# A joint GNN stage: accumulator copies moved on ScalarE, a kernel ring of ten slots, late squares on VectorE

## The chip, the cores and the metric

One core of a Trainium2 chip runs the whole kernel. Its engines work beside each other, each through its own list of instructions in order, and wait for each other by semaphores: TensorE (PE) multiplies, VectorE (DVE) and ScalarE (ACT) work element by element, GpSimd (POOL) does small powers, SyncE (SP) issues most DMAs; ScalarE issues some too. The metric is the device time of one execution in microseconds (us).

## The reference

Four graph layers follow each other on a table x of 4096 nodes by 128 features, with one adjacency matrix adj of 4096 x 4096. Each takes h = relu(layernorm(x)) and adds its result to x. Cut to what matters:

```
layer 0:  x += relu([h, adj @ h] @ W.T + b)
layer 1:  t  = h @ W + B
          S  = exp(-(1/r - 1/mu)^2 / (2 sigma^2))  where r = adj < 0.5, off the diagonal; else 0
          x += S @ t
layer 2:  attention: f1, f2 from a second input; logits = adj * (f1[:, None] + f2[None, :])
          x += softmax(leaky_relu(logits) masked by adj > 0) @ h
layer 3:  normalised adjacency, nearest neighbours, a second normalised product
```

Layer 0 needs adj @ h, and layer 1 needs S, which is made of adj alone. The table t of layer 1 needs layer 0's result, but S does not.

## The kernel before, in words

The kernel works on transposed blocks: a block is 512 output nodes (8 blocks), a chunk is 512 source nodes (8 chunks), so a block times a chunk is a tile of 128 x 2048 values. All of it is fp32.

**The joint first stage** does layers 0 and 1 together. For block b, TensorE goes through the eight chunks (`stream_chunk`, lines 387 and 392: first W0x, then four groups of matmuls a chunk) and sums adj @ h into PSUM bank 0. SP streams the chunks into four slots; a slot is free when TensorE has used it and VectorE has added it to the degree sums (`degree_adds`). Layer 1's tiles are called units (`UNITS`, 64 of them); a unit is one tile of S times its piece of table 1 (`kernel_unit`, line 405). From block 2 on, TensorE does six units beside each block, after chunks 0, 1, 3, 4, 6 and 7 (`BESIDE`); units 36 to 63 follow when the stream is over.

**Making a unit of S.** ScalarE loads the raw tile (ring of four). VectorE masks it (`mask`, line 1021; tiles on the diagonal have four small instructions more, line 1018). ScalarE takes Ln and Exp for 1/r (`inverse`, lines 720 and 722), one of the two squares it (VectorE at line 1026, ScalarE at line 727: even units VectorE, odd ones ScalarE, from unit 44 on three of four VectorE), and ScalarE takes the last Exp (`kernel`: line 732 behind VectorE's square, line 735 behind its own). ScalarE's order is inverse(k), then kernel(k-1). A unit lies in one of eight slots of the tile `work`; inverse(k) waits until TensorE has used unit k-8. VectorE's order is written out: behind the degree adds of a chunk in `BESIDE` comes unit(k), which is mask(k+2) and square(k), with k eight units ahead of TensorE's.

**Ending a block** goes through four engines, one block late: ScalarE copies bank 0 to yT (`copy_result0`, line 711), which frees the bank for the next block's line 387. In the next block, after chunk 0, TensorE sums the degrees of the last block (`degrees`, line 462); VectorE's first add of the block waits for that, since both use dsum. After chunk 1 TensorE turns yT (line 436), VectorE adds it to x and takes the row statistics, GpSimd makes the scale, ScalarE normalises the rows (`normal_rows`, line 690), TensorE turns these after chunk 5 (`turn_rows`, line 443), ScalarE copies them to yT (`copy_turned`, line 702), TensorE multiplies by W1 after chunk 7 (`next_table`, line 450), and VectorE writes table 1 (line 1008), which the next units need.

Where ScalarE does its three steps in its list is written by unit number: for block b the copy stands before inverse(6b+2), or before inverse(5) for block 0; the rows before inverse(6b+5), the turned copy before inverse(6b+6).

**When the stream is over**, the units of chunk 7 end the strips of layer 1 one after another. VectorE copies a strip's accumulator (line 1038), TensorE turns it (line 436), VectorE adds it to x and takes statistics (`end_block1`), GpSimd scales, ScalarE writes the rows for layer 2.

**Layer 2** follows row tile by row tile: ScalarE makes a penalty (line 763), VectorE the logits (lines 1098 to 1108) with the row of f2 in every partition (`f2_bc`, 128 x 4096), ScalarE the weights (line 767), TensorE turns and multiplies them (lines 529 and 537).

Of the kernel before, what the change touches and what calls it, by code (L numbers as in the profile page):

```python
# [42 lines left out]
RAWS = 4  # L43
PARTS = 8
WIDE = 6
AHEAD = 2
UNITS = ([(c, i) for c in range(NC - 1) for i in range(WIDE)] + [(c, WIDE) for c in range(NC - 1)]
         + [(NC - 1, i) for i in range(WIDE + 1)] + [(c, WIDE + 1) for c in range(NC)])
NU = len(UNITS)
LAST_OF = [max(k for k in range(NU) if UNITS[k][1] == i) for i in range(NB)]  # L50
BESIDE = {0: 0, 1: 1, 3: 2, 4: 3, 6: 4, 7: 5}
# [11 lines left out]
def gnn_kernel(nc, x_in, adj, adjT, w0T, b0, w1, b1, mu, sigma, inlT, wf, wf1, bf1, wf2, bf2,  # L63
# [7 lines left out]
    table4_dram = nc.dram_tensor("table4_plain", (N, P), F32, kind="Internal").ap()  # L71
    table4s_dram = nc.dram_tensor("table4_scaled", (N, P), F32, kind="Internal").ap()
    table4_rows = table4_dram.rearrange("(t p) d -> p t d", p=P)
    table4s_rows = table4s_dram.rearrange("(t p) d -> p t d", p=P)

    ctx = ExitStack()
    with ctx:
# [103 lines left out]
        def part_of(k):  # L181
            return Q[:, CW * (k % PARTS):CW * (k % PARTS + 1)]

# [3 lines left out]
        def squared_on_vector(k):  # L187
            return k % 2 == 0 if k < 44 else k % 4 != 3

# [12 lines left out]
        def block_cols(T, b):  # L202
# [5 lines left out]

        par_f, par_in, b32_in = (sem(n) for n in ("par_f", "par_in", "b32_in"))
        x_ld = [sem(f"x_ld{i}") for i in range(4)]  # L210
# [10 lines left out]
        s_h, s_turned, s_ht, s_gmm, s_g = (sem(n) for n in ("s_h", "s_turned", "s_ht", "s_gmm", "s_g"))  # L221
        wf_ok, s_vmm, s_v, f2_mm, f2_ok, f1_mm, f1_pick, f1_sum, f1_ok = (
            sem(n) for n in ("wf_ok", "s_vmm", "s_v", "f2_mm", "f2_ok", "f1_mm", "f1_pick", "f1_sum", "f1_ok"))

# [55 lines left out]
        def _(sp):  # L280
# [27 lines left out]
            for n in range(STREAMS, NB * NC):  # L308
                stream_slot_free(n - STREAMS)
                load_stream(n)  # L310

            def load_row(r):
                sp.dma_start(row_of(r), adj_v[:, r, :]).then_inc(row_in[r % RS], 16)

            for r in range(NT):
                if r < 2:
                    stream_slot_free(NB * NC - 4 + 2 * r)
                    stream_slot_free(NB * NC - 3 + 2 * r)
                elif r < RS:
                    sp.wait_ge(r_log, NU - 2 * (RS - 1 - r))  # L320
                else:
                    sp.wait_ge(p_turned, 4 * (r - RS + 1))
                load_row(r)
# [18 lines left out]
        def _(pe):  # L342
# [164 lines left out]
            for k in range(first_unit, NU):  # L507
                kernel_unit(k)
                if k == first_unit:
                    degrees(NB - 1)  # L510
                if k == first_unit + 1:
                    turn_result0(NB - 1)
                if k == first_unit + 7:
                    turn_rows(0, NB - 1)
                if k == first_unit + 9:
                    next_table(0, NB - 1, [(epi01, W1)])
                if k - 2 in LAST_OF[0:WIDE]:
                    turn_result1(LAST_OF.index(k - 2))
                if k == LAST_OF[WIDE] + 4:
                    turn_result1(WIDE)  # L520
# [119 lines left out]
        def _(act):  # L640
# [72 lines left out]
            def inverse(k):  # L713
                act.wait_ge(s_mask, k + 1)
                if k >= PARTS:
                    act.wait_ge(used[1], k - PARTS + 1)
                elif k == 4:
                    act.wait_ge(f1_mm, NB)
                    act.wait_ge(s_turned, NB)
                nc.scalar.activation(part_of(k), raw_of(k), ACT.Ln, bias=tiny_c).then_inc(r_log, 1)  # L720
                act.wait_ge(r_log, k + 1)
# [16 lines left out]
            for k in range(NU):  # L738
                for b in range(NB):
                    first = AHEAD + 3 if b == 0 else WIDE * (b + 1) - 4  # L740
                    if k == first:
                        copy_result0(b)
                    if k == max(first, WIDE * (b + 1) - 1):
                        normal_rows(0, b, stage, [(h_turned[0], b)])
                    if k == WIDE * (b + 1) + (2 if b == NB - 1 else 0):
                        copy_turned(0, b)
# [7 lines left out]
            def penalty(r):  # L754
                act.wait_ge(row_in[r % RS], 16 * (r // RS + 1))
                if r >= 2:
                    act.wait_ge(mx_ok, r - 1)
                elif r == 1:
                    act.wait_ge(used[1], NU - PARTS + 1)
                else:  # L760
                    act.wait_ge(g_ok[0], NB)
                    act.wait_ge(deg_mm, NB)
# [138 lines left out]
        def _(dve):  # L901
# [156 lines left out]
            dve.wait_ge(f1_sum, NB)  # L1058
            nc.vector.tensor_scalar(f1_col, f1_col, bf1_c, None, ALU.add).then_inc(f1_ok, 1)

            for b in range(1, NB):
                for c in range(NC):
# [8 lines left out]
                    if b >= AHEAD and c in BESIDE:  # L1071
                        unit((b - AHEAD) * WIDE + BESIDE[c] + PARTS)
                table1(b - 1)

            first_unit = (NB - AHEAD) * WIDE
            for k in range(first_unit, LAST_OF[WIDE - 1] + 3):
                if k + PARTS < NU:
                    unit(k + PARTS)
                if k == first_unit:
                    degree_out(NB - 1)  # L1080
                if k == first_unit + 1:
                    add_rows(0, NB - 1)
                    row_stats(0, NB - 1)
                if k == first_unit + 10:
                    table1(NB - 1)
# [37 lines left out]

            dve.wait_ge(f1_ok, 1)
            for r in range(NT):
# [222 lines left out]
```

## Time and profile before

| what | value |
| --- | --- |
| median of 3 runs | 1970.15 us (1970.13 to 1973.79) |
| the profiled execution | 1969.0 us, span 1967.3 us |
| PE busy | 1695.1 us (86%) |
| DVE busy | 1304.5 us (66%) |
| ACT busy | 1025.6 us (52%) |
| POOL busy | 300.4 us (15%) |

The span is what the trace covers, from its first instruction to its last; the execution's own time is 1.7 us longer. The busy shares are averages over stages with different limits: the joint first stage takes about the first 700 us, attention runs to about 1165 us, layer 3 fills the rest. A row of a timeline gives the start, the duration, the engine, the line and, in brackets, how long the engine had been idle and who ended that.

### The profile page before, as it was taken

What the parts mean: (1) busy time and instruction counts of PE and PEld (TensorE: products, weight loads), DVE (VectorE), ACT (ScalarE), POOL (GpSimd) and SP (SyncE); (2) the same over time, 40 slices, a digit from 0 to 9 for tenths busy, and PEclk for the clock granted to TensorE, in tenths of its full rate; (3) what the DMA queues carried; (4) which work ended last, traced back from release to release, by engine and by line L of the source; (5) the groups of instructions that cost most, each with busy time, mean ns of one, the idle gap of its engine ahead of it and who ended that gap; (6) DMA issues with size and microseconds to landing.
All of it is one profiled execution on the core that took longest, in us unless ns stands there. A gap on an engine that the chain in (4) does not pass through costs nothing.

```text
span 1967.3 us, 16305 instructions
## 1 busy us (share of the span) xinstructions
PE 1695.1 (86%) x5636; PEld 944.9 (48%) x5636; DVE 1304.5 (66%) x1252; ACT 1025.6 (52%) x816; POOL 300.4 (15%) x235
## 2 busy tenths in 40 slices
PE   4968889888983578788988889999989999989998
PEld 2523334433431247777877774444434444434443
DVE  4667667656776589999999941221259999943322
ACT  1557677757799678788888851000034445410000
POOL 1000000000020120111111113000000110137770
PEclk8989889988996789899989999999989999999999
DMA  9558577656755214334433438888800000059994
GB/s 302 182 184 287 209 257 256 224 205 226 284 157 165 76 72 171 134 136 170 165 146 140 166 138 268 297 274 281 279 16 0 11 0 11 11 189 352 362 363 152
DMA packets 158423, 359.95 MB, mean 183 GB/s; under 512 B 8464, under 2 KB 17552, under 8 KB 154272
## 3 DMA queue, kind: packets, MB, share of 16 engines
q1 hardware_dynamic: 112320, 274.74, 40.7%
q10 hardware_dynamic: 40176, 69.74, 10.2%
q0 software_dynamic: 5872, 14.75, 2.3%
q8 instruction: 32, 0.52, 0.1%
q14 instruction: 23, 0.19, 0.0%
HBM read 352.92 MB, written 6.29 MB: 183 GB/s over the span
## 4 chain that ended last, share of the span: by engine, by line
PE 50%; DVE 19%; ACT 15%; issue 14%; POOL 1%; DMA 1%; ACTq 1%; DVEq 0%; POOLq 0%
PE ps L418 21%; PE ps L392 10%; DVE work L1177 7%; PE ps L405 7%; ACT work L720 3%; PE ps L537 3%; PE ps L529 3%; DVE adj_ring L1101 3%; DVE adj_ring L1098 3%; ACT adj_ring L767 3%; DVE work L1179 2%; ACT work L722 2%; ACT work L732 2%; ACT work_small L763 1%; ACT work L777 1%
## 5 line engine op out<-in xcount | busy, mean ns | idle before, releaser
L615 PE MATMUL ps<-work 128*128 128x512 f32 x512 | 267.4, 604 | 10.7 <-ACT work L845 4.8
L405 PE MATMUL ps<-work,table_b 128*128 128x512 f32 x512 | 240.2, 618 | 22.4 <-DVE table_b L1008 22.4
L392 PE MATMUL ps<-adj_ring,table_a 128*128 128x512 f32 x512 | 238.9, 614 | 5.3 <-DMA adj_ring<-in_adjT 5.3
L418 PE MATMUL ps<-adj_ring,table_a 128*128 128x512 f32 x512 | 224.8, 600 | 7.0 <-ACT table_a L858 5.0
L537 PE MATMUL ps<-work,table_a 128*128 128x256 f32 x1024 | 227.9, 381 | 2.6 <-ACT table_a L690 2.6
L418 PE MATMUL ps<-adj_ring,table_b 128*128 128x512 f32 x512 | 223.5, 593 | 1.6 <-POOL work L1277 1.6
L529 PE MATMUL ps<-ident,adj_ring 128*128 128x128 f32 x1024 | 146.2, 304 | 80.6 <-ACT adj_ring L767 41.0
L537 PEld LDWEIGHTS ps<-work,table_a 128*128 128x128 f32 x1024 | 193.3, 191 | 28.4 <-ACT table_a L690 3.0
L845 ACT ACTIVATE work<-ps 128x2048 f32<-128x2048 f32 x64 | 119.6, 1877 | 159.2 <-DVE work L1179 111.1
L720 ACT ACTIVATE work<-adj_ring,columns 128x2048 f32<-128x2048 f32 x64 | 127.7, 1996 | 117.6 <-PE ps L405 117.6
L529 PEld LDWEIGHTS ps<-ident,adj_ring 128*128 128x128 f32 x1024 | 130.6, 157 | 96.4 <-ACT work L777 48.1
L405 PEld LDWEIGHTS ps<-work,table_b 128*128 128x128 f32 x512 | 100.8, 200 | 145.1 <-issue 145.1
L1247 POOL TENSOR_TENSOR small<-small,columns 128x4 f32<-128x4 f32 x16 | 56.1, 3503 | 743.5 <-DVE small L977 743.5
L392 PEld LDWEIGHTS ps<-adj_ring,table_a 128*128 128x128 f32 x512 | 99.9, 199 | 125.4 <-issue 118.0
L418 PEld LDWEIGHTS ps<-adj_ring,table_a 128*128 128x128 f32 x512 | 97.8, 192 | 128.8 <-issue 126.1
L418 PEld LDWEIGHTS ps<-adj_ring,table_b 128*128 128x128 f32 x512 | 95.9, 190 | 115.8 <-issue 115.8
L1177 DVE MAX8 work<-work 128x8 f32<-128x4096 f32 x32 | 141.1, 4410 | 15.4 <-ACT work L845 14.4
L615 PEld LDWEIGHTS ps<-work 128*128 128x128 f32 x512 | 97.0, 192 | 109.5 <-issue 85.8
L1021 DVE SCALAR_TENSOR_TENSOR adj_ring<-adj_ring 128x2048 f32<-128x2048 f32 x64 | 146.0, 2285 | 2.5 <-DMA adj_ring<-in_adjT 2.2
L1098 DVE SCALAR_TENSOR_TENSOR adj_ring<-f_bc,small,adj_ring 128x4096 f32<-128x4096 f32 x32 | 143.3, 4480 | 6.1 <-ACT work_small L763 6.1
L1026 DVE SCALAR_TENSOR_TENSOR work<-work,columns 128x2048 f32<-128x2048 f32 x37 | 87.0, 2350 | 85.1 <-ACT work L722 85.1
L1179 DVE FIND_INDEX8 work<-work 128x8 uint32<-128x4096 f32 x32 | 141.4, 4419 | 0.0
(154 smaller groups left out, 2119.2 us busy)
## 6 DMA issues: line engine op xcount, KB each, us to landing
adj_ring<-in_adjT SPq DMA_DIRECT2D x192, 1024.0 KB, 5.5
adj_ring<-in_adjT ACTq DMA_DIRECT2D x64, 1024.0 KB, 7.3
adj_ring<-in_adj SPq DMA_DIRECT2D x32, 2048.0 KB, 7.7
work<-in_inlT SPq DMA_DIRECT2D x8, 512.0 KB, 10.9
x_feat<-in_x SPq DMA_DIRECT2D x4, 512.0 KB, 7.4
table_plain<-h_stage POOLq DMA_DIRECT2D x8, 256.0 KB, 4.2
table_a<-table_plain POOLq DMA_DIRECT2D x1, 2048.0 KB, 12.6
table_scaled<-table_a POOLq DMA_DIRECT2D x4, 512.0 KB, 3.9
```

The lines of the kernel that those rows point to most:

```text
L392: mm = nc.tensor.matmul(bank(0), Ga[:, CT * c + k, :], A[:, n % STREAMS, k * BW:(k + 1) * BW], start=False, stop=c == NC - 1 and k == CT - 1)
L405: mm = nc.tensor.matmul(acc1(i), Gb[:, CT * c + t, :], part_of(k)[:, t * BW:(t + 1) * BW], start=c == 0 and t == 0, stop=c == NC - 1 and t ...
L418: mm = nc.tensor.matmul(acc(b), G[:, CT * c + k, :], src(c, k), start=(c == 0 and k == 0), stop=(c == NC - 1 and k == CT - 1))
L529: mm = nc.tensor.transpose(turn[q % 2][:, t, :], row_of(r)[:, j * P:(j + 1) * P], ident[:, :])
L537: mm = nc.tensor.matmul(acc(g, h * 256, 256), Ga[:, j, :], src[:, j - NT // 2 * part, :], start=j == 0, stop=j == NT - 1)
L615: nc.tensor.matmul(bank(j), z_st[u], zT[:, j * BW:(j + 1) * BW], start=True, stop=False)
L720: nc.scalar.activation(part_of(k), raw_of(k), ACT.Ln, bias=tiny_c).then_inc(r_log, 1)
L845: nc.scalar.activation(keys[u][:, 2048 * h:2048 * (h + 1)], bank(4 * h, 4), ACT.Copy).then_inc(key_ok, 1)
L1021: nc.vector.scalar_tensor_tensor(r, r, 0.5, r, ALU.is_lt, ALU.mult).then_inc(s_mask, 1)
L1098: nc.vector.scalar_tensor_tensor(row, f2_bc[:, :], f1_col[:, r:r + 1], row, ALU.add, ALU.mult).then_inc(t_ok, 1)
L1177: nc.vector.max(kval[:, k, :], keys[u]).then_inc(v8_ok, 1)
L1179: nc.vector.max_index(kidx_g[:, k, :], kval[:, k, :], keys[u]).then_inc(i8_ok, 1)
```

## The change

Five things change together, all in the joint first stage and its end.

1. ScalarE's steps get tables of their own: `RESULT_AT`, `ROWS_AT` and `TURNED_AT`. The copy of block 0 moves from before inverse(5) to before inverse(3); the other copies keep their place, before inverse(6b+2). The rows of blocks 1 to 7 move from before inverse(6b+5) to before inverse(6b+7), the turned copies from before inverse(6b+6) to before inverse(6b+8), but for block 7, where the latter stays. The rows of block 0 move from 5 to 6, its turned copy from 6 to 7.
2. The ring of units has ten slots instead of eight up to unit 49. The two new slots are the two halves of `f2_bc`. From unit 50 on, units go round the eight old slots. inverse(k) waits for the unit that was last in its slot (`BEFORE`). VectorE's order keeps its eight units of lead (`LEAD`).
3. So the row of f2 is parked: SP writes it (16 KB) to memory behind stream load 12 and loads it back into all partitions (2 MB) before row tile 2, once unit 49 is used. inverse(8) waits for the first, VectorE's logits for the second.
4. Units from 40 on are all squared on VectorE: 41, 43, 47, 51, 55, 59 and 63 move there.
5. On TensorE, after the stream, the last rows are turned after unit 41 (before: 43) and the last next_table comes after unit 43 (before: 45); VectorE's last table 1 stands after unit(50) instead of unit(54). The penalty of row 1 waits for the last unit of slot 0, which is now 58 (before: 56). A semaphore of f1 is merged into another.

```diff
-PARTS = 8
+PARTS = 10
+LAST_PARTS = 8
+LEAD = 8
+PART_OF = [k % PARTS if k < 5 * PARTS else (k - 5 * PARTS) % LAST_PARTS for k in range(NU)]
+BEFORE = [max((j for j in range(k) if PART_OF[j] == PART_OF[k]), default=None) for k in range(NU)]
+LAST_OF_PART0 = max(k for k in range(NU) if PART_OF[k] == 0)
+RESULT_AT = [3, 8] + [WIDE * b + PARTS - 8 for b in range(2, NB)]
+ROWS_AT = [6] + [WIDE * b + PARTS - 3 for b in range(1, NB)]
+TURNED_AT = [7] + [WIDE * b + PARTS - 2 for b in range(1, NB)]
...
         def part_of(k):
-            return Q[:, CW * (k % PARTS):CW * (k % PARTS + 1)]
+            u = PART_OF[k]
+            return Q[:, CW * u:CW * (u + 1)] if u < 8 else f2_bc[:, CW * (u - 8):CW * (u - 7)]
...
         def squared_on_vector(k):
-            return k % 2 == 0 if k < 44 else k % 4 != 3
+            return k % 2 == 0 or k >= 40
...
                 load_stream(n)
+                if n == NC + STREAMS:
+                    sp.wait_ge(f2_ok, NB)
+                    sp.dma_start(f2_row.unsqueeze(0), f2_bc[0:1, :]).then_inc(f2_moved, 16)
...
                 elif r < RS:
+                    if r == 2:
+                        sp.wait_ge(used[1], 5 * PARTS)
+                        sp.dma_start(f2_bc[:, :], f2_row.partition_broadcast(P)).then_inc(f2_moved, 16)
                     sp.wait_ge(r_log, NU - 2 * (RS - 1 - r))
...
+                if k == first_unit + 5:
+                    turn_rows(0, NB - 1)
                 if k == first_unit + 7:
-                    turn_rows(0, NB - 1)
-                if k == first_unit + 9:
                     next_table(0, NB - 1, [(epi01, W1)])
...
             def inverse(k):
                 act.wait_ge(s_mask, k + 1)
-                if k >= PARTS:
-                    act.wait_ge(used[1], k - PARTS + 1)
+                if BEFORE[k] is not None:
+                    act.wait_ge(used[1], BEFORE[k] + 1)
                 elif k == 4:
                     act.wait_ge(f1_mm, NB)
                     act.wait_ge(s_turned, NB)
+                elif k == 8:
+                    act.wait_ge(f2_moved, 16)
...
-                    first = AHEAD + 3 if b == 0 else WIDE * (b + 1) - 4
-                    if k == first:
+                    if k == RESULT_AT[b]:
                         copy_result0(b)
-                    if k == max(first, WIDE * (b + 1) - 1):
+                    if k == ROWS_AT[b]:
                         normal_rows(0, b, stage, [(h_turned[0], b)])
-                    if k == WIDE * (b + 1) + (2 if b == NB - 1 else 0):
+                    if k == TURNED_AT[b]:
                         copy_turned(0, b)
...
                     if b >= AHEAD and c in BESIDE:
-                        unit((b - AHEAD) * WIDE + BESIDE[c] + PARTS)
+                        unit((b - AHEAD) * WIDE + BESIDE[c] + LEAD)
...
-                if k == first_unit + 10:
+                if k == first_unit + 6:
                     table1(NB - 1)
...
-            dve.wait_ge(f1_ok, 1)
+            dve.wait_ge(f1_sum, NB + 1)
+            dve.wait_ge(f2_moved, 32)
             for r in range(NT):
                 logits(r)
```

## Rows read from the trace of the kernel before

**Rows 1.** Waits, 90 to 720 us: who waited; total us, times, longest.
```profile
PE ps L387 <- ACT y_turned L711: 64.5, 7, 16.8
```
**Rows 2.** TensorE's timeline, 170 to 540 us: start, us, line; idle before in brackets.
```profile
172.26 0.95 PE L462 MATMUL ps<-columns,work_small 128*128 128x1 f32 x8
...
288.49 2.07 PE L387 MATMUL ps<-table_b,work_small 128*128 128x512 f32 x2 [8.69 <-ACT y_turned L711]
...
298.25 0.95 PE L462 MATMUL ps<-columns,work_small 128*128 128x1 f32 x8
...
306.45 7.03 PE L392 MATMUL ps<-adj_ring,table_a 128*128 128x512 f32 x16
313.32 3.60 PE L405 MATMUL ps<-work,table_b 128*128 128x512 f32 x8
...
327.05 0.60 PE L443 MATMUL ps<-ident,h_stage 128*128 128x128 f32 x4
...
486.04 0.95 PE L462 MATMUL ps<-columns,work_small 128*128 128x1 f32 x8
...
534.81 5.34 PE L405 MATMUL ps<-work,table_b 128*128 128x512 f32 x8 [4.74 <-DVE table_b L1008]
```
**Rows 3.** ScalarE's timeline, block 4, 319 to 351 us.
```profile
319.05 1.91 ACT L722 ACTIVATE work<-work 128x2048 f32<-128x2048 f32 x1
...
320.86 1.99 ACT L735 ACTIVATE work<-work,columns 128x2048 f32<-128x2048 f32 x1
322.76 1.63 ACT L690 ACTIVATE h_stage<-x_feat,small 128x128 f32<-128x128 f32 x4
...
346.35 2.00 ACT L727 ACTIVATE work<-work,columns 128x2048 f32<-128x2048 f32 x1
348.26 2.08 ACT L732 ACTIVATE work<-work,columns 128x2048 f32<-128x2048 f32 x1
350.25 0.67 ACT L711 ACTIVATE y_turned<-ps,columns 128x512 f32<-128x512 f32 x1
```
**Rows 4.** VectorE's timeline, block 4, 320 to 328 us.
```profile
320.99 2.35 DVE L1026 SCALAR_TENSOR_TENSOR work<-work,columns 128x2048 f32<-128x2048 f32 x1 [1.50 <-ACT work L722]
...
325.65 2.28 DVE L1021 SCALAR_TENSOR_TENSOR adj_ring<-adj_ring 128x2048 f32<-128x2048 f32 x1
```
**Rows 5.** Timelines of VectorE and ScalarE, 100 to 155 us.
```profile
104.84 0.69 DVE L953 TENSOR_REDUCE small<-y_turned 128x4 f32<-128x512 f32 x1
...
117.74 0.67 ACT L711 ACTIVATE y_turned<-ps,columns 128x512 f32<-128x512 f32 x1
...
125.53 1.23 DVE L991 TENSOR_TENSOR work_small<-adj_ring 128x1024 f32<-128x1024 f32 x1 [15.40 <-PE ps L462]
...
152.45 2.35 DVE L1026 SCALAR_TENSOR_TENSOR work<-work,columns 128x2048 f32<-128x2048 f32 x1 [3.91 <-ACT work L722]
```
**Rows 6.** Timelines of ScalarE, TensorE and VectorE, 540 to 720 us.
```profile
540.25 2.00 ACT L720 ACTIVATE work<-adj_ring,columns 128x2048 f32<-128x2048 f32 x1 [1.55 <-PE ps L405]
...
683.36 2.01 ACT L720 ACTIVATE work<-adj_ring,columns 128x2048 f32<-128x2048 f32 x1 [1.45 <-PE ps L405]
...
683.10 0.60 PE L436 MATMUL ps<-ident,y_turned 128*128 128x128 f32 x4
...
696.96 4.49 DVE L1098 SCALAR_TENSOR_TENSOR adj_ring<-f_bc,small,adj_ring 128x4096 f32<-128x4096 f32 x1 [6.13 <-ACT work_small L763]
...
698.15 13.90 PE L405 MATMUL ps<-work,table_b 128*128 128x512 f32 x32
...
713.54 4.47 DVE L1098 SCALAR_TENSOR_TENSOR adj_ring<-f_bc,small,adj_ring 128x4096 f32<-128x4096 f32 x1
```
**Rows 7.** Busy view, 900 to 1000 us: span, then PE, PEld, DVE, ACT, POOL.
```profile
900.00:1000.00 100.00, 82.74 (x479) 74.24 (x478) 98.35 (x73) 82.78 (x66) 17.86 (x5) 0.91 0.39 146
```
**Rows 8.** DMA issues: tiles, queue, count, KB each, us to landing.
```profile
adj_ring<-in_adj SPq DMA_DIRECT2D x32, 2048.0 KB, 7.7
...
work_small<-in_b ACTq DMA_DIRECT2D x1, 64.0 KB, 6.3
```

More of the change, by code:

```diff
@@ L72, in gnn_kernel @@
     table4s_dram = nc.dram_tensor("table4_scaled", (N, P), F32, kind="Internal").ap()
+    f2_row = nc.dram_tensor("f2_row", (N,), F32, kind="Internal").ap()
     table4_rows = table4_dram.rearrange("(t p) d -> p t d", p=P)
@@ L203, in block_cols @@
             return T[:, bass.ds(b * BW, BW)]
-        par_f, par_in, b32_in = (sem(n) for n in ("par_f", "par_in", "b32_in"))
+        par_f, par_in, b32_in, f2_moved = (sem(n) for n in ("par_f", "par_in", "b32_in", "f2_moved"))
         x_ld = [sem(f"x_ld{i}") for i in range(4)]
@@ L221, in gnn_kernel @@
         s_h, s_turned, s_ht, s_gmm, s_g = (sem(n) for n in ("s_h", "s_turned", "s_ht", "s_gmm", "s_g"))
-        wf_ok, s_vmm, s_v, f2_mm, f2_ok, f1_mm, f1_pick, f1_sum, f1_ok = (
-            sem(n) for n in ("wf_ok", "s_vmm", "s_v", "f2_mm", "f2_ok", "f1_mm", "f1_pick", "f1_sum", "f1_ok"))
+        wf_ok, s_vmm, s_v, f2_mm, f2_ok, f1_mm, f1_pick, f1_sum = (
+            sem(n) for n in ("wf_ok", "s_vmm", "s_v", "f2_mm", "f2_ok", "f1_mm", "f1_pick", "f1_sum"))
         used = {i: sem(f"used{i}") for i in (0, 1, 3, 4)}
@@ L758, in penalty @@
                 elif r == 1:
-                    act.wait_ge(used[1], NU - PARTS + 1)
+                    act.wait_ge(used[1], LAST_OF_PART0 + 1)
                 else:
@@ L1058, in _ @@
             dve.wait_ge(f1_sum, NB)
-            nc.vector.tensor_scalar(f1_col, f1_col, bf1_c, None, ALU.add).then_inc(f1_ok, 1)
+            nc.vector.tensor_scalar(f1_col, f1_col, bf1_c, None, ALU.add).then_inc(f1_sum, 1)
             for b in range(1, NB):
@@ L1076, in _ @@
             for k in range(first_unit, LAST_OF[WIDE - 1] + 3):
-                if k + PARTS < NU:
-                    unit(k + PARTS)
+                if k + LEAD < NU:
+                    unit(k + LEAD)
                 if k == first_unit:
```

## The prediction

> **What bounds the kernel now.** The waits view of the joint first stage comes first: TensorE (PE) stands still before line 387, the first matmul of a block, until ScalarE's copy at line 711 has emptied the accumulator: 64.5 us in 7 places [rows 1]. TensorE's own timeline shows the pattern: a block opens after 8.69 us of idleness, its first matmuls take a slow 2.07 us, and from one degree sum (line 462) to the next a block takes 62.8 us, (486.04 - 172.26) / 5 [rows 2]. ScalarE's timeline says why the copy is late [rows 3]: it stands behind unit 6b+1's Ln, Exp, Square and unit 6b's last Exp, and that Ln was released by the block's own last kernel unit (ring of eight). VectorE stands 1.50 us for a square's input in mid-block [rows 4], but begins each block only when TensorE's degree sum is through, after 15.40 us of idleness in block 1 [rows 5]. The work is not the limit: sixteen pieces of matmul take 6.87 us (start 306.45, the next at 313.32; the row's 7.03 holds the drain), so a chunk or a unit of eight takes 3.43. A block of 14 such pieces (48.1) and small matmuls (start and degree sum 0.9 and 0.8, two transposes 0.44 each, next table 0.9) needs 51.6 to 51.7 us. The rest is 8.69 of idleness and about 2.4 of slow clock.
>
> Below, T is the start of a block's degree sum, line 462. The sum is made against the profiled 1969.0 us; the median shown is 1.15 above that.
>
> **Start (blocks 0 and 1).** Block 0's copy now stands before unit 3's inverse. It needs the last f1 sum, which starts at 104.84 and takes 0.69: 105.5 instead of 117.74 [rows 5]. TensorE, idle 16.8 us here [rows 1], starts block 1 12.2 us earlier, and VectorE's adds, which started at 125.53 on that release, move with it. ScalarE does unit 3 after the copy; nothing waits, as unit 2's square on VectorE, which its next Exp needs, comes later than the copy anyway. VectorE later waited 3.91 us for unit 6's inverse, because ScalarE stood behind the copies; with unit 6 before that square by about 3 us, this goes. Its adds free the stream slots, so the loads, table 1 and the first kernel unit follow: T of block 2 comes 12.2 + 3.9 = 16.1 earlier, of which I take 15.9 (the copy's hand-over and a colder first chunk eat a little). Bounds 12.2 and 16.8.
>
> **Blocks 2 to 7: where the wait goes.** Inverse 6b+1 needs only the unit at chunk 4, so ScalarE can stand ready when chunk 7 ends, and the copy, 0.67 us, lies beside the last unit's 3.43. The 8.69 go. What is late next? VectorE's order is not changed: LEAD keeps its squares eight units ahead of TensorE, so ScalarE's lead of ten is capped by them. The square at chunk 3 ends at 320.99 + 2.35 - 1.50 (a wait that then falls away) = 321.84, T + 23.6 [rows 2, 4]. ScalarE is there about 3 us before and stands. Then in its queue come: last Exp of that unit 2.08, Ln 2.00, Exp 1.91, last Exp of the next 1.99, and only now the normalised rows, 1.63 [rows 3, 6]: T + 33.2. They were two units earlier (322.76 in this block, T + 24.5, done at T + 26.1). TensorE wants them for the transpose at 327.05, T + 28.8 [rows 2]. So a stall of 4.4 us opens in mid-block, behind it chunk 6 and everything to the next T. It feeds itself each block, because VectorE starts from T. After it, the table copy ends about T + 41 and the next table wants it at T + 44: free.
>
> The clock: idle for 4.74 us, the unit at 534.81 took 5.34 where a warm one takes 3.43 and 0.16 of drain [rows 2], 1.7 more; after 8.69 the loss was about 2.4. I take 1.8 per stall (0 to 2.4 as bounds). The Trainium skill ("TensorE: Matmul & The Clock Gate", "HAM oscillation — how this bites in real kernels") says that a kernel which lets the array idle between bursts keeps paying for half clock after each gap, which speaks against a change that halves a gap instead of closing it; the trace agrees by the 5.34 us. Without that rule the five blocks would come out 9 us shorter.
>
> A block: 51.7 + 4.4 + 1.8 = 57.9 instead of 62.8. From T of block 2 to T of block 7: 5 x 4.9 = 24.3 us won. Bounds 0 (ring of no use) and 5 x 11.1 = 55 (no stall).
>
> Block 7 is dearer: units 41 and 43 are now squared on VectorE, so the rows stand behind a square that follows two adds, a mask (2.28) and itself 2.35 [rows 4]: about 1 us later, stall 5.4. From T to unit 36: 28.8 + 5.4 + 0.4 + 10.3 + 0.9 + 3.4 + 1.8 = 51.1, before 534.81 - 486.04 = 48.8 [rows 2]. 2.3 us lost; the 4.74 us wait for table 1 is in the 48.8 and gone.
>
> **Tail, units 36 to 63.** ScalarE bounds it. Its first Ln after the last copy started at 540.25, 5.4 us after unit 36 [rows 2, 6]; now the copy ends 2.7 us before it: 8.1 won. Squares 47, 51, 55 and 59 leave ScalarE at 2.00 each [rows 3]: 8.0. VectorE pays 2.35 each beside it: mask and square make 4.6 of the some 5.9 us (Ln 2.00, Exp 1.91, Exp 2.08) that a unit then costs ScalarE; were VectorE the slower one, the 8.0 would be lost. Sum 16.1. Moving the last rows, table and copies costs nothing, as TensorE has units in stock there.
>
> The very end loses. Unit 63's square is now in VectorE's queue ahead of end_block1 of strip 3 and the next copy. Its inverse starts at 683.36 and ends at 687.3 [rows 6], the square at 689.6; only then come the new rows for which TensorE's transpose, before at 683.10, waits: 690.4. With 1.8 for the clock the last unit, which ended at 698.15 + 13.90 = 712.05, ends at 721.1. VectorE copies the last accumulator between row 0's and row 1's logits: row 1 starts at 721.9 instead of 713.54, 8.3 us lost. ScalarE's one Square less does not help, and penalty 1, which now waits for unit 58, is not the last. Everything after is bound by VectorE (98.35 of 100 us busy in attention [rows 7]), so the 8.3 passes on whole. Bounds 0 and 12.
>
> **The parked row.** SP's store of 16 KB stands between stream loads 12 and 13; its wait for f2_ok is over before 104.84, as f2 stands ahead of f1 in each slice [rows 5]. Behind it are the loads, which in block 1 wait for VectorE anyway. Inverse 8 on ScalarE waits for that store, with all of ScalarE's work behind it; it is issued about 114 (125.53 + 1.23 - 12.2, when slot 8 is free), and inverse 8 comes behind block 1's copy, some 10 us ahead of T of block 2, at about 146. The reload, 2 MB, waits on SP for unit 49, with rows 2 and 3 behind it; those wait for units 62 and 64 anyway. Unit 49 ends some 57 us after unit 36 begins (14 pieces of 3.43, the waiting transposes, the next table); VectorE's first logits begin 696.96 - 534.81 = 162.2, less 16.1, plus 3 for unit 63's square, 149 after it [rows 2, 6]: 92 us of cover. A row load of 2 MB takes 7.7 us [rows 8]: cost nothing. The worst price in the rows is the small broadcast, 64 KB in 6.3 us, or 202 for 2 MB if it goes by bytes. I take the row load, as its lines are as long. f1's semaphore and two slots in f2_bc cost nothing: same instructions, other addresses.
>
> **Sum.** 15.9 + 24.3 - 2.3 + 16.1 - 8.3 = 45.7: 1923.3, with 1.15 for the median 1924.
>
> **Rivals.**
> B, the stall doesn't open: the squares come early enough and TensorE runs through. Five blocks at 51.7 (31 less) and block 7 without 5.4 + 1.8: 1924 - 38 = 1886. For it: only 4.4 us of 51.7 decide. Against: VectorE's path to T + 23.6 has no idle time left.
> C, the ring brings nothing: held by VectorE's squares at eight, ScalarE copies as late as before. Only start and squares remain: 1924 + 24.3 + 8.1 - 2.3 = 1954. Against: inverse 6b+1 needs a square that is done at chunk 6.
> D, slower: the reload goes by bytes at the small broadcast's rate. 202 - 92 = 110 us on VectorE's first logits: 2034. It decides from 92 + 46 = 138 us on. For it: no row shows a broadcast of long lines; against: the 7.7.
>
> **Chances.** Forecast 0.60, B 0.20, C 0.14, D 0.06. Range 1882 to 1952: it takes in most of B and part of C; the forecast's own is 1912 to 1938. Less than 0.2% is what a measurement of this kernel cannot tell from no change. Faster 0.92 (forecast, B, nearly all of C), same 0.02 (edge of C), slower 0.06 (D).
>
> **What would show it.** Right: line 387 hardly waits from block 2 on; line 443 waits some 4 us for ScalarE's line 690 in each of blocks 2 to 7; ScalarE waits for VectorE's square before it; blocks of 58 us; T of block 2 near 156; line 436 waits long for strip 4 and row 1's logits begin 8 to 9 us after row 0's end. Wrong: no wait at line 443 (B), 8.7 us still at 387 (C), VectorE's first logits released by a DMA (D).

## The result and the profile after

The changed kernel takes 1928.4 us (median of four, 1927.1 to 1928.6), the kernel before 1971.5 beside it (1970.1 to 1973.8): ratio 0.978, 95% interval 0.9768 to 0.9792. The profiled execution took 1927.1 us (span 1925.4) where that of before took 1969.0: 41.9 less. Lines have moved: the copy of the accumulator is now line 727 (711), the first matmul of a block 403 (387), the rows 706 (690), their transposition 459 (443), the next table 466 (450), the degree sum 478 (462), the unit 421 (405), the transposition of a result 452 (436), VectorE's square 1043 (1026), its add 998 (981) and the logits 1115 (1098). In the rows below also stand ScalarE's Ln and Exp, 738 and 740 (720, 722), its last Exp, 750 (732), its turned copy, 718 (702), a chunk of the stream, 408 (392), VectorE's copy of a strip, 1055 (1038), and its table 1, 1025 (1008).

The waits of the joint first stage (engine, line, who ended the wait: us in total, times, longest), which answer to [rows 1]:

```profile
ACT work L750 <- DVE work L1043: 48.4, 14, 6.4
...
ACT y_turned L727 <- PE ps L466: 33.8, 7, 5.7
PE ps L459 <- ACT h_stage L706: 33.1, 7, 6.1
...
PE ps L403 <- ACT y_turned L727: 5.5, 2, 4.7
```

TensorE no longer waits for the copy, the copy waits for TensorE; but it waits once a block for the rows, and ScalarE in turn for a square. Block 4 in the timelines of the engines (start, us, engine, line; in brackets the idle time before it and who ended that), beside [rows 2 to 4]:

```profile
270.90 0.95 PE L478 MATMUL ps<-columns,work_small 128*128 128x1 f32 x8
292.06 2.35 DVE L1043 SCALAR_TENSOR_TENSOR work<-work,columns 128x2048 f32<-128x2048 f32 x1
294.44 2.10 ACT L750 ACTIVATE work<-work,columns 128x2048 f32<-128x2048 f32 x1 [2.99 <-DVE work L1043]
302.17 1.63 ACT L706 ACTIVATE h_stage<-x_feat,small 128x128 f32<-128x128 f32 x4
...
303.86 0.66 PE L459 MATMUL ps<-ident,h_stage 128*128 128x128 f32 x4 [4.00 <-ACT h_stage L706]
304.35 5.29 PE L408 MATMUL ps<-adj_ring,table_a 128*128 128x512 f32 x8
309.48 3.60 PE L421 MATMUL ps<-work,table_b 128*128 128x512 f32 x8
...
317.50 0.69 ACT L727 ACTIVATE y_turned<-ps,columns 128x512 f32<-128x512 f32 x1 [5.36 <-PE ps L466]
320.67 1.02 PE L403 MATMUL ps<-table_b,work_small 128*128 128x512 f32 x2
328.40 0.95 PE L478 MATMUL ps<-columns,work_small 128*128 128x1 f32 x8
```

Read it from the square: it ends at 294.41, T + 23.5 with T = 270.90; ScalarE, idle until then, does four things and the rows, to T + 32.9; TensorE has stood 4.00 us for them, and the chunk behind the stall takes 5.29 us instead of 3.60. At the block's end line 403 starts without a wait.

The start, beside [rows 5], and the end of the units with the first two rows of logits, beside [rows 6]:

```profile
104.89 0.69 ACT L727 ACTIVATE y_turned<-ps,columns 128x512 f32<-128x512 f32 x1 [3.91 <-DVE small L970]
105.63 2.07 PE L403 MATMUL ps<-table_b,work_small 128*128 128x512 f32 x2 [4.69 <-ACT y_turned L727]
155.90 0.95 PE L478 MATMUL ps<-columns,work_small 128*128 128x1 f32 x8
...
630.98 2.00 ACT L738 ACTIVATE work<-adj_ring,columns 128x2048 f32<-128x2048 f32 x1 [1.61 <-PE ps L421]
633.01 1.91 ACT L740 ACTIVATE work<-work 128x2048 f32<-128x2048 f32 x1
634.96 2.35 DVE L1043 SCALAR_TENSOR_TENSOR work<-work,columns 128x2048 f32<-128x2048 f32 x1 [8.12 <-ACT work L740]
637.22 0.68 DVE L998 TENSOR_TENSOR x_feat<-ps,x_feat 128x512 f32<-128x512 f32 x1
637.96 1.12 PE L452 MATMUL ps<-ident,y_turned 128*128 128x128 f32 x4 [7.08 <-DVE x_feat L998]
638.87 5.64 PE L421 MATMUL ps<-work,table_b 128*128 128x512 f32 x8
648.12 4.47 DVE L1115 SCALAR_TENSOR_TENSOR adj_ring<-f_bc,small,adj_ring 128x4096 f32<-128x4096 f32 x1
670.07 4.47 DVE L1115 SCALAR_TENSOR_TENSOR adj_ring<-f_bc,small,adj_ring 128x4096 f32<-128x4096 f32 x1
```

The rows from 630.98 on show a ring through four engines: unit 55 on TensorE lets ScalarE's inverse 63 start, VectorE squares it, only behind the square stands the add that TensorE's transposition waits for, and behind that the next unit. Units 60 to 63 go round like this, 13.5 us each.

The difference, cut at points that both traces have (us won; inverse 60 is ScalarE's Ln of unit 60, at 643.82 before and 590.38 after):

| stretch | predicted | measured |
| --- | --- | --- |
| start to T of block 2: 172.26 and 155.90 | 15.9 | 16.4 |
| T of block 2 to T of block 7 (486.04 and 445.60) | 24.3 | 24.1 |
| T of block 7 to inverse 60: 157.8 and 144.8 | 13.8 | 13.0 |
| inverse 60 to row 1's logits (713.54 and 670.07): 69.7 and 79.7 | -8.3 | -10.0 |
| from there to the end | 0 | -1.6 |
| sum | 45.7 | 41.9 |

### The profile page after: what moved, and what is told of

The parts are those of the page before. It is cut to its first block, busy times and chain, and to the rows that moved or that the text cites. A ratio compares the mean times of both kernels' runs of the same rounds, so it can differ in the third digit from the quotient of the medians.

```text
span 1925.4 us, 16307 instructions
## 1 busy us (share of the span) xinstructions
PE 1694.9 (88%) x5636; PEld 947.7 (49%) x5636; DVE 1321.7 (69%) x1259; ACT 1011.3 (53%) x809; POOL 300.1 (16%) x235
## 4 chain that ended last, share of the span: by engine, by line
PE 51%; DVE 19%; ACT 14%; issue 13%; DMA 1%; POOL 1%; ACTq 1%; DVEq 0%; POOLq 0%
PE ps L434 22%; PE ps L421 9%; DVE work L1195 7%; PE ps L408 7%; ACT adj_ring L784 4%; PE ps L545 4%; PE ps L553 4%; DVE work_small L1012 2%; DVE work L1197 2%; ACT work_small L780 2%; ACT work L794 2%; DVE work L1043 2%; ACT work L738 2%; ACT work L780 1%; DVE adj_ring L1118 1%
## 5 line engine op out<-in xcount | busy, mean ns | idle before, releaser
L421 PE MATMUL ps<-work,table_b 128*128 128x512 f32 x432 | 204.5, 623 | 1.4 <-DVE table_b L1025 1.4
L1123 DVE SCALAR_TENSOR_TENSOR adj_ring<-adj_ring 128x4096 f32<-128x4096 f32 x32 | 141.3, 4416 | 0.0
L1012 DVE TENSOR_TENSOR work_small<-work_small,adj_ring 128x1024 f32<-128x1024 f32 x112 | 136.9, 1223 | 3.4
L794 ACT ACTIVATE work<-ps 128x1024 f32<-128x1024 f32 x128 | 124.8, 1022 | 26.0 <-PE ps L545 26.0
## 6 DMA issues: line engine op xcount, KB each, us to landing
table_a<-table_plain POOLq DMA_DIRECT2D x1, 2048.0 KB, 13.5
```

The costliest lines, as they stand in the source:

```text
L421: mm = nc.tensor.matmul(acc1(i), Gb[:, CT * c + t, :], part_of(k)[:, t * BW:(t + 1) * BW], start=c == 0 and t == 0, stop=c == NC - 1 and t ...
L794: nc.scalar.activation(dst, turn[q % 2], ACT.Copy).then_inc(pt_ok, 1)
L1012: nc.vector.tensor_tensor(dsum, dsum, r[:, 2 * BW * h:2 * BW * (h + 1)], ALU.add).then_inc(deg_add, 1)
```

## The experiments

Each kernel is the changed one with the edit shown (the last two stand on top of all edits together), timed in three rounds beside the kernel before.

**The rows two units earlier.**

```diff
-ROWS_AT = [6] + [WIDE * b + PARTS - 3 for b in range(1, NB)]
+ROWS_AT = [6] + [WIDE * b + PARTS - 5 for b in range(1, NB)]
```

> Edit: the normalised rows of blocks 1 to 7 stand again before inverse(6b+5), two units earlier; all else as in the changed kernel. Theory S (rows stand behind ScalarE's Exp, which stands behind VectorE's square at T + 23.6): TensorE no longer waits for the rows at its transpose after chunk 5 (4.0 to 5.1 us a block now), and the slow clock behind that goes. Next in line is the turned copy before inverse(6b+8): it ends about T + 40.2, the next table wants it at T + 39.5, so under 1 us a block, and 3 in block 7. Blocks of 52.5 us instead of 57.9: 5 x 5.4 + 3.7 = 31 less, 1897 us (1890 to 1902). Rival G (the rows wait for GpSimd's scale, or for a ring slot that TensorE frees): moving them in ScalarE's list helps nothing, ScalarE stands at them instead: 1928.

Measured: 1899.1 us, ratio 0.964 (0.9624 to 0.9657), 29 less than the changed kernel. TensorE's waits in 150 to 540 us:

```profile
PE ps L466 <- ACT y_turned L718: 13.3, 7, 5.2
PE ps L421 <- DVE table_b L1025: 2.8, 2, 1.7
```

The wait for the rows is gone: it came from the place where the change put them, not from GpSimd's scale or a slot. What is late next is the turned copy, 0.5 to 1.4 us a block before block 7.

**The turned copies one unit earlier as well.**

```diff
-ROWS_AT = [6] + [WIDE * b + PARTS - 3 for b in range(1, NB)]
-TURNED_AT = [7] + [WIDE * b + PARTS - 2 for b in range(1, NB)]
+ROWS_AT = [6] + [WIDE * b + PARTS - 5 for b in range(1, NB)]
+TURNED_AT = [7] + [WIDE * b + PARTS - 3 for b in range(1, NB)]
```

> Edit: rows before inverse(6b+5) and the turned copy before inverse(6b+7) instead of 6b+8. Theory S: with the turned copy at T + 32 nothing of ScalarE's is late any more, blocks come down to their work, 51.7 us: 5 x 6.2 + 6.5 = 37.5 less than the changed kernel, 1891 us (1885 to 1896), 6 less than with the rows alone. Rival: the turned copy is not the next limit (it is hidden by chunk 6), then the same time as with the rows alone; or VectorE's table 1 becomes it, then line 421 waits for VectorE and the time is above 1897.

Measured: 1896.6 us, ratio 0.9628 (0.9612 to 0.9644), 2.5 less than with the rows alone, not 6, and just above the range expected. The blocks did what was expected: no wait for ScalarE is left in them, and T of block 7 stands at 413.44 instead of 419.49. From T of block 2 a block takes (413.44 - 155.49) / 5 = 51.59 us:

```profile
155.49 0.95 PE L478 MATMUL ps<-columns,work_small 128*128 128x1 f32 x8
413.44 0.95 PE L478 MATMUL ps<-columns,work_small 128*128 128x1 f32 x8
...
461.58 5.25 PE L421 MATMUL ps<-work,table_b 128*128 128x512 f32 x8 [4.11 <-DVE table_b L1025]
551.24 1.11 PE L452 MATMUL ps<-ident,y_turned 128*128 128x128 f32 x4 [30.25 <-DVE y_turned L1055]
558.22 2.00 ACT L738 ACTIVATE work<-adj_ring,columns 128x2048 f32<-128x2048 f32 x1 [2.21 <-PE ps L421]
```

Half of the 6.05 won is given back behind them: the degree sum that ends block 7 is 4.5 earlier (table 1 is late by 4.11), inverse 60, in the last row, 3.8 (561.98 with the rows alone), row 1's logits 3.1. TensorE then stands 30.25 us where it stood 23.31: ScalarE makes the units of the tail and sets its pace.

**Unit 63's square back on ScalarE.**

```diff
-            return k % 2 == 0 or k >= 40
+            return k % 2 == 0 or 40 <= k < NU - 1
```

> Edit: unit 63 alone is squared on ScalarE again. Theory S: the square of unit 63 in VectorE's list holds back strip 3's addition, TensorE's transpose of strip 4 and with it the last units; without it row 1's logits come some 10 us earlier relative to inverse(60) (69.7 instead of 79.7 us behind it), ScalarE pays one Square of 2 us that nobody waits for: 1918.5 us (1916 to 1922). Rival P: the time is lost at ScalarE's second penalty, which now waits for unit 58 instead of 56 (8.9 us idle in the trace): that wait stays, 1928.

Measured: 1915.4 us, ratio 0.972 (0.9704 to 0.9736), 13 less, where 10 were expected; 12.1 by the profiled spans. From inverse 60 (588.70) to row 1's logits (659.47) are 70.8 us instead of 79.7. So the square at the end costs 8.9. The other 3.2 lie elsewhere: 1.7 this execution is ahead before inverse 60, most of it (1.4) already at T of block 2 where the kernels don't differ, and the 1.5 from row 1 to the end, which the changed kernel loses, are kept.

**The block's square one chunk earlier on VectorE.** The unit behind chunk 3 moves to chunk 2, on VectorE alone.

```diff
+SQUARE_AT = {0: 0, 1: 1, 2: 2, 4: 3, 6: 4, 7: 5}
...
-                    if b >= AHEAD and c in BESIDE:
-                        unit((b - AHEAD) * WIDE + BESIDE[c] + LEAD)
+                    if b >= AHEAD and c in SQUARE_AT:
+                        unit((b - AHEAD) * WIDE + SQUARE_AT[c] + LEAD)
```

> Edit: on VectorE alone, the third unit of a block (its mask and square) stands behind the adds of chunk 2 instead of chunk 3; the rows stay where the changed kernel has them. Theory S: the square ends 2.5 us earlier (two adds of a chunk), ScalarE is there already (3.0 us idle), so the rows come 2.5 us earlier and TensorE's stall at them is 1.5 instead of 4.0 us in blocks 2 to 6; block 7's stays about 5, as there unit 41's square decides. Slow clock 0.1 to 1.8. Blocks of 53.3 to 55.0: 14 to 23 us less, 1910 us (1904 to 1915). Rival G (GpSimd's scale or a ring slot decides when the rows come): the stall stays, 1928.

Measured: 1907.0 us, ratio 0.9679 (0.9663 to 0.9695), 21 less. Block 3 in its timeline (one line further down: the transposition is line 460, a chunk 409):

```profile
239.97 0.66 PE L460 MATMUL ps<-ident,h_stage 128*128 128x128 f32 x4 [1.39 <-ACT h_stage L707]
240.46 3.60 PE L409 MATMUL ps<-adj_ring,table_a 128*128 128x512 f32 x8
```

The square is what held the rows: a chunk earlier, the stall falls from 4.00 to 1.39 us in blocks 2 to 4. That is 2.6 a block, but the blocks fall by 4.3 (209.61 to 262.82, 53.2 us instead of 57.5), for the chunk behind the short stall takes 3.60 us and not 5.29. In blocks 5 and 6 the stall is 2.32 us; the chunk behind it takes 3.60 in the one and 4.72 in the other. The Trainium skill ("TensorE: Matmul & The Clock Gate", "HAM oscillation — how this bites in real kernels") describes matmuls in batches with waits between that start throttled again each time; the stalls of 4.00 us agree, those of 1.39 us were not paid for a second time.

**Block 0's copy back before inverse(5).**

```diff
-RESULT_AT = [3, 8] + [WIDE * b + PARTS - 8 for b in range(2, NB)]
+RESULT_AT = [5, 8] + [WIDE * b + PARTS - 8 for b in range(2, NB)]
```

> Only the copy of block 0 goes back, from before inverse(3) to before inverse(5), as in the kernel before. Theory: the whole gain at the start, T of block 2 at 155.90 instead of 172.26 (16.4 us), comes from this place, 12.2 from the copy and 3.9 from unit 6, which then stands behind it again: 1928.4 + 16.4 = 1944.8 (1942 to 1947), T of block 2 near 172. Rival: the 3.9 us on VectorE's square came away because the rows of block 0 stand one unit later; those stay, so only 12.2 come back: 1940.6. Second rival: ScalarE, which bounds the tail, would have lost the start's gain anyway: below 1938.

Measured: 1939.4 us, ratio 0.9843 (0.9827 to 0.986), 11 more than the changed kernel: the first rival. T of block 2 is 167.34, 11.4 later. But the executions differ a little ahead of the copy already: the last f1 sum, for which it waits, starts at 104.84 in the kernel before, at 104.10 in the changed one and at 103.09 here. Counted from there, T of block 2 follows after 67.4, 51.8 and 64.3 us. So the copy is worth 12.5, and 3.2 came from the rows of block 0 standing one unit later; 0.7 of the 16.4 lay ahead of both.

```profile
115.99 0.67 ACT L727 ACTIVATE y_turned<-ps,columns 128x512 f32<-128x512 f32 x1
128.46 2.00 ACT L738 ACTIVATE work<-adj_ring,columns 128x2048 f32<-128x2048 f32 x1 [11.79 <-DVE adj_ring L1038]
139.84 1.63 ACT L706 ACTIVATE h_stage<-x_feat,small 128x128 f32<-128x128 f32 x4
```

In the kernel before, the rows stood right behind the copy, and ScalarE waited 20.19 us for them, to 138.60, with inverse 5 behind. Here inverse 5 is done first, and VectorE finds unit 6 ready; its wait of 3.91 us is gone.

**Squares shared as before.**

```diff
-            return k % 2 == 0 or k >= 40
+            return k % 2 == 0 if k < 44 else k % 4 != 3
```

> Squares shared as in the kernel before (even units below 44, then three of four, on VectorE; 41, 43, 47, 51, 55, 59 and 63 back on ScalarE). The prediction's sum: 8.0 us lost in the tail, 8.3 won at the end, 1 won in block 7, so 1927. Theory after the run with unit 63's square alone on ScalarE, which took 12.0 us off the profiled time: 1928.4 + 8 - 12 - 1 = 1923.4 (1920 to 1926). Rival: late squares on VectorE pay as a whole, 4 x 2.0 in the tail and nothing lost at the end: 1936.

Measured: 1923.2 us, ratio 0.9759 (0.9743 to 0.9775), as the theory had it. Inverse 60 starts at 596.62, 6.2 later than in the changed kernel, and row 1's logits are 69.1 behind it, 10.6 less. Taken together, the late squares on VectorE cost the changed kernel 5 us.

**VectorE's adds ahead of its squares, behind the stream.** The two calls move up in their loop.

```diff
             for k in range(first_unit, LAST_OF[WIDE - 1] + 3):
+                if k - 3 in LAST_OF[0:WIDE]:
+                    end_block1(LAST_OF.index(k - 3))
+                if k - 1 in LAST_OF[0:WIDE]:
+                    copy_result1(LAST_OF.index(k - 1))
                 if k + LEAD < NU:
                     unit(k + LEAD)
...
-                if k - 3 in LAST_OF[0:WIDE]:
-                    end_block1(LAST_OF.index(k - 3))
-                if k - 1 in LAST_OF[0:WIDE]:
-                    copy_result1(LAST_OF.index(k - 1))
```

> Only VectorE's order behind the stream changes: a strip's add and statistics and the next strip's copy stand ahead of the mask and square of the same turn, no longer behind. Theory: the last four units go round in a ring of one (TensorE's unit 52, ScalarE's inverse 60, VectorE's square 60, the add, TensorE's transpose, unit 53), 13.5 us each; with the add ahead of the square, transposes wait for the square of one unit earlier, two units share a round and a unit costs 6.5 to 7.5. Unit 57 then starts about 29 us earlier than its 644.78, row 1's logits at about 641 instead of 670.07: 1928.4 - 29 = 1899 (1895 to 1906). Rival: the ring of eight slots alone makes the round (inverse 60 waits for unit 52 whatever VectorE does), nothing gained: 1928. Second rival: only the square of unit 63 counts, as when it alone went to ScalarE: 1915.

Measured: 1905.2 us, ratio 0.9668 (0.9652 to 0.9684), 23 less; 29 were the middle of the expectation, 1906 its edge. TensorE's transpositions of strips 0 to 4:

```profile
577.80 1.11 PE L452 MATMUL ps<-ident,y_turned 128*128 128x128 f32 x4 [15.10 <-DVE y_turned L1055]
589.44 1.11 PE L452 MATMUL ps<-ident,y_turned 128*128 128x128 f32 x4 [5.99 <-DVE x_feat L998]
597.03 0.66 PE L452 MATMUL ps<-ident,y_turned 128*128 128x128 f32 x4 [0.93 <-DVE x_feat L998]
605.55 1.11 PE L452 MATMUL ps<-ident,y_turned 128*128 128x128 f32 x4 [4.42 <-DVE x_feat L998]
610.93 0.66 PE L452 MATMUL ps<-ident,y_turned 128*128 128x128 f32 x4
```

In the changed kernel these five stand at 584.11 to 637.96, four rounds of 13.5 us; here the four take 33.1 (610.93 - 577.80), 8.3 each, and every other one hardly waits: a unit on TensorE now lies beside the work on the next square. The Trainium skill ("PSUM — Partial Sum Buffer", "Engine vs sequencer instructions") says that the queues of ScalarE and VectorE are strictly first in, first out. The ring of the changed kernel agrees: with nothing changed but the order, the add no longer waits for a square that it has nothing to do with.

**Eight slots again.** The rows and turned copies stand where eight slots allow them.

```diff
-PART_OF = [k % PARTS if k < 5 * PARTS else (k - 5 * PARTS) % LAST_PARTS for k in range(NU)]
+PART_OF = [k % 8 for k in range(NU)]
-ROWS_AT = [6] + [WIDE * b + PARTS - 3 for b in range(1, NB)]
-TURNED_AT = [7] + [WIDE * b + PARTS - 2 for b in range(1, NB)]
+ROWS_AT = [6] + [WIDE * b + PARTS - 5 for b in range(1, NB)]
+TURNED_AT = [7] + [WIDE * b + PARTS - 4 for b in range(1, NB)]
```

> Units go round eight slots again (rows and turned copies before inverse(6b+5) and inverse(6b+6), which eight slots need); the copies of the accumulator stand where the changed kernel has them, f2 is still parked, the squares stay on VectorE. Theory: the wait before line 403 went because of the ten slots; with eight it comes back, blocks cost 62.8 us again, T of block 7 is 470 instead of 413 to 420 in the kernels with the same early rows; ScalarE has then time to run ahead, so that the tail is as in the changed kernel: 1928.4 + 22 = 1951 (1944 to 1957). Rival: the place of the copy and of the rows does it and the two slots bring nothing: 1899, as with the rows two units earlier in ten slots.

Measured: 1961.5 us, ratio 0.9953 (0.9936 to 0.9969); the theory's direction, 10 us beyond its middle. The wait before line 403 is back. In the waits of TensorE, 150 to 540 us:

```profile
PE ps L403 <- ACT y_turned L727: 43.4, 5, 8.7
```

and in the timeline:

```profile
270.90 2.07 PE L403 MATMUL ps<-table_b,work_small 128*128 128x512 f32 x2 [8.69 <-ACT y_turned L727]
```

T of block 7 is 468.14 (470 expected). The 10 us lie behind it: from there to row 1's logits are 235.7 us, in the changed kernel 224.5. With eight slots ScalarE waits for TensorE unit by unit (107.6 us in 28 places of 150 to 500 us) and enters the tail, whose pace it sets, with less in stock: it starts inverse 45 6.1 us behind the degree sum that ends block 7 (530.87 and 524.77), in the changed kernel just ahead of it (499.44 and 499.62). From that sum to inverse 60 it takes 98.6 us instead of 90.8; another 2.6 are lost in block 7, where table 1 is late by 7.18. The expectation had left that out.

**All edits together.** Rows and turned copies earlier, and the two calls of the adds moved up as above.

```diff
-ROWS_AT = [6] + [WIDE * b + PARTS - 3 for b in range(1, NB)]
-TURNED_AT = [7] + [WIDE * b + PARTS - 2 for b in range(1, NB)]
+ROWS_AT = [6] + [WIDE * b + PARTS - 5 for b in range(1, NB)]
+TURNED_AT = [7] + [WIDE * b + PARTS - 3 for b in range(1, NB)]
...
+                if k - 3 in LAST_OF[0:WIDE]:
+                    end_block1(LAST_OF.index(k - 3))
...
```

> The rows two units earlier, the turned copies one unit earlier, and VectorE's adds ahead of its squares behind the stream. Theory: the two gains stand in different stretches and add up, 1896.6 - 23.2 = 1873.4 (1869 to 1879). Rival: ScalarE, which bounds the tail and has taken back half of what the earlier turned copies won, leaves no room for the adds: above 1880.

Measured: 1872.1 us, ratio 0.9497 (0.9481 to 0.9513). The two gains add up.

**On top of it, strips turned one unit later on TensorE.**

```diff
-                if k - 2 in LAST_OF[0:WIDE]:
-                    turn_result1(LAST_OF.index(k - 2))
+                if k - 3 in LAST_OF[0:WIDE]:
+                    turn_result1(LAST_OF.index(k - 3))
```

> As the kernel with all three edits, and TensorE turns each strip one unit later behind the stream. Theory: TensorE's four waits for VectorE's add (15.3 us with the adds first, each with a cold unit behind it) mostly go, since a unit lies between; but units 60 to 63 still cost ScalarE some 6 us each, so that only the last wait, 4 us and 2 for the clock behind it, is won at the end: 1873.4 - 6 = 1867 (1862 to 1872). Rival: ScalarE has a unit in stock at every one of these waits, or the strips' rows for layer 2 come later and hold ScalarE: 1873 or more.

Measured: 1868.1 us, ratio 0.9481 (0.9465 to 0.9496), 4 less than with all edits, inside the range. The reason given did not hold: the four waits for the add are still 15.3 us (14.7 without this edit). Row 1's logits do start 6.6 earlier (609.30 instead of 615.85), but 3.0 of that is there at T of block 2 already, where the kernels don't differ. What won the rest was not settled.

**Or unit 63's square on ScalarE instead.**

```diff
-            return k % 2 == 0 or k >= 40
+            return k % 2 == 0 or 40 <= k < NU - 1
```

> As the kernel with all three edits, and unit 63's square on ScalarE. Theory: once the adds are first, that square holds only one add (the one at 618.26 in the kernel with the adds first); on ScalarE it gives TensorE's last eight units back some 4 us, and costs ScalarE 2.0 that are not last: 1869 (1866 to 1872), no longer the 12 us that it brought alone. Rival: the gain stays 12: 1861. Second rival: the 2.0 us are last, through the penalty: 1875.

Measured: 1866.7 us, ratio 0.9473 (0.9457 to 0.9488), 5.5 less than with all edits. The square's price depends on what stands behind it: 13 us in the changed kernel, 5.5 with the adds first, where one add is left behind it (TensorE's sixth transposition of a strip waits 3.29 us for that add with all edits, and not here). This is the lowest median, 62 us below the changed kernel and some 104 below the kernel before, though its runs (1865.5 to 1868.0) overlap those of the version with the later turns (1866.1 to 1869.8).

## Why the prediction came out as it did

Forecast were 1924 us, measured 1928.4.

**What bounded it, and where the wait went: right.** The 8.69 us before line 403 went, and ten slots took them: with eight they are back. VectorE's square was named as what holds ScalarE next, with its end at T + 23.6 (measured 23.5), the rows at T + 33.2 (32.9), a stall of 4.4 (4.00 in blocks 2 to 4, 4.93 and 4.92 in 5 and 6) and 1.8 for the clock (5.29 - 3.60 = 1.7). A block came out at 57.9; measured is 57.94 in the mean, 57.5 in blocks 2 to 4 and 58.8 and 58.4 in 5 and 6. Two runs bear out the cause, and not only the sum: the rows placed earlier, and the square placed earlier, each take the stall away or down.

**The start: right in size, half wrong in cause.** The 12.2 for the copy are 12.5 when counted from the last f1 sum. The other 3.9 were put down to unit 6's place behind the copies, so that moving the copy would free them; with the copy back in its old place they stayed away. What freed them was that the rows of block 0, for which ScalarE had stood 20.19 us, moved behind inverse 5 (3.2).

**Block 7 and the tail: 13.8 predicted, 13.0 measured.** The squares' share was too high: 8.0 by four squares of 2.00, while with them given back it takes 6.2 longer from the degree sum that ends block 7 to inverse 60 (499.69 to 596.62, instead of 499.62 to 590.38).

**The end: the mechanism right, the term too small.** The square of unit 63 does stand ahead of the add; it cost 8.9 by the run that took it away, not 8.3, and 10.0 were lost between inverse 60 and row 1's logits; the other 1.1 lie in the three rounds from inverse 60 to 63, 40.6 us instead of 39.5. And the prediction saw a single late square where there is a ring: units 60 to 62 went round through VectorE's queue in the kernel before already (ScalarE's Ln at 643.82, 656.66 and 669.91), and the larger prize, 23 us, lay in the order of VectorE's adds.

**From row 1 on: the step that failed.** "The 8.3 passes on whole" took attention to shift as one piece. VectorE's logits do, row by row, but 1.6 us more are lost at the last row, where ScalarE's turned copy, with the last weights behind it, waits for TensorE and not for VectorE. The first row is of the kernel before, the second of the changed one:

```profile
1155.53 0.60 ACT L702 ACTIVATE y_turned<-ps 128x512 f32<-128x512 f32 x1 [2.19 <-PE ps L443]
1113.75 0.60 ACT L718 ACTIVATE y_turned<-ps 128x512 f32<-128x512 f32 x1 [3.89 <-PE ps L459]
```

TensorE turns the last weights but one 432.1 us behind row 1's logits there, 430.4 in the kernel before. This too goes with unit 63's square: the two runs that give it back to ScalarE and leave the adds where they were lose 0.1 in this stretch (TensorE at 430.5 and 430.4), the changed kernel and the five others with that order 1.6 to 1.8. How the lag lasts through all the rows was not settled, nor were the 1.3 to 3.2 that the four kernels with the adds first lose here.

**The parked row: right that it costs nothing, wrong in its price.** Its reload (2 MB) is issued at 556.38, and no logits wait for a DMA. In the mean rates of the stretches behind it (us; then each engine's busy time; the last three are the granted clock of TensorE, the DMA share and GB/s):

```profile
556.00:560.00 4.00, 4.00 (x10) 1.71 (x9) 2.73 (x2) 4.00 (x3) 0.00 (x0) 1.00 0.75 227
560.00:564.00 4.00, 3.21 (x8) 1.14 (x6) 2.73 (x3) 3.97 (x3) 0.00 (x0) 1.00 1.07 453
564.00:568.00 4.00, 0.00 (x0) 0.00 (x0) 4.00 (x2) 3.97 (x3) 0.00 (x0) 0.98 0.92 361
568.00:572.00 4.00, 0.00 (x0) 0.00 (x0) 2.73 (x3) 4.00 (x3) 0.00 (x0) 0.50 0.85 261
572.00:576.00 4.00, 0.00 (x0) 0.00 (x0) 2.73 (x2) 3.97 (x3) 0.00 (x0) 0.50 0.39 99
```

The raw tiles, 1 MB in every 5.82 us of ScalarE's pace, make 180 GB/s; what the four stretches to 572 carry above that is 2.3 MB (47 + 273 + 181 + 81 GB/s for 4 us each). So the reload has landed by about 572, 16 us after its issue as an estimate, twice the 7.7 that the prediction took, and 76 before the first logits. Rival D is out.

**The rivals.** B's blocks of 51.7 exist: 51.59 when rows and turned copies come early. Its time, 1886, doesn't: such a kernel takes 1897, since block 7 waits for table 1 and ScalarE's tail gives back part. C, the ring of no use, was priced at 1954; with eight slots forced the kernel takes 1961.

## What to carry to other kernels

When a copy is moved out of a wait, follow the same engine's queue to the next step that somebody needs: here the rows, placed two units too late, cost 29 us where the whole change won 43. In a pipeline through several engines, look for the ring at its end, where one short add stands behind work that it doesn't need: putting it first cost nothing and brought 23 us. And price a moved instruction with what stands behind it in its new queue, not with its own duration.

## What the runs showed of the hardware

A stall of 4.00 us was paid twice, by itself and by a chunk of 5.29 us instead of 3.60; one of 1.39 us only once; of two stalls of 2.32 us in one kernel, one was paid once (3.60) and one twice (4.72). While TensorE stood idle, the granted clock fell from 1.00 to 0.50 (2.4 to 1.2 GHz) in the rows above, and the groups of eight behind waits of 4.11 and 7.08 us there took 5.25 and 5.64. A DMA that spreads a row of 16 KB over all partitions (2 MB) took some 16 us beside other loads, as an estimate from the mean rates.
